# Front of a fused transformer block: warm-up on a cleared tile, context split in halves, value weights loaded earlier

**Trace summary.** One profiled execution on the slowest core, in us unless ns is written; L12 is line 12 of the kernel. 1 busy time (PEld: TensorE's weight loads), 2 busy tenths in 40 slices (PEclk: granted clock), 3 DMA queues, 4 the chain that ended last, 5 costly groups with the idle time before them and its releaser, 6 DMA issues.

```text
span 1696.6 us, 26201 instructions
## 1 busy us (share of the span) xinstructions
PE 1664.6 (98%) x9420; PEld 1446.5 (85%) x9420; DVE 864.3 (51%) x1430; ACT 664.8 (39%) x1789; POOL 690.9 (41%) x505
## 2 busy tenths in 40 slices
PE   8999999999999999999979999989999999999999
PEld 7888888888988888888867887878898888889887
DVE  5544344443443434434453343766656755665675
ACT  6432233222332223322232222565555655555563
POOL 4622343223433244332345433546434553543445
PEclk9999999999999999999989999989999999999999
DMA  5110110101101011011001111010110110100011
GB/s 206 54 53 28 53 53 25 53 28 53 52 25 53 28 53 49 29 42 38 20 25 50 44 46 46 32 57 25 44 38 32 45 38 32 37 32 26 26 51 50
DMA packets 30897, 74.97 MB, mean 44 GB/s; under 512 B 5776, under 2 KB 10256, under 8 KB 30832
## 3 DMA queue, kind: packets, MB, share of 16 engines
q1 hardware_dynamic: 30832, 74.10, 13.0%
HBM read 71.99 MB, written 2.10 MB: 44 GB/s over the span
## 4 chain that ended last, share of the span: by engine, by line
PE 94%; POOL 2%; DVE 2%; ACT 1%; issue 1%; DMA 1%; SPq 0%; DVEq 0%; ACTq 0%
PE banks L55 27%; PE banks L57 27%; PE banks L56 27%; PE banks L469 3%; PE banks L452 3%; PE banks L1515 3%; PE banks L461 2%; PE banks L1522 2%; DMA rawV<-in_x_wV 1%; PE banks L206 0%; POOL rstd L178 0%; DVE resid L1239 0%; ACT xT_hi L215 0%; PE banks L512 0%; DMA g_swapped<-in_l_b 0%
## 5 line engine op out<-in xcount | busy, mean ns | idle before, releaser
L937 POOL TENSOR_TENSOR x_probs<-x_probs,x_inv 128x512 f32<-128x512 f32 x64 | 66.6, 1041 | 462.2 <-DVE x_inv L778 462.2
L1946 POOL TENSOR_TENSOR g_swapped<-g_swapped,rawB 128x512 f32<-128x512 f32 x80 | 103.7, 1299 | 185.1 <-ACT g_swapped L1653 185.1
L631 ACT COPY x_pT<-banks 128x512 f32<-128x512 f32 x64 | 37.5, 588 | 335.9 <-PE banks L461 335.9
L55 PE MATMUL banks<-wtV_hi,cT_lo 128*128 128x256 f32 x512 | 145.2, 284 | 0.0
L57 PE MATMUL banks<-wtV_hi,cT_hi 128*128 128x256 f32 x512 | 144.8, 283 | 0.0
L56 PE MATMUL banks<-wtV_lo,cT_hi 128*128 128x256 f32 x512 | 144.7, 283 | 0.0
L786 DVE COPY x_k<-banks 128x512 f32<-128x512 f32 x60 | 41.5, 692 | 135.6 <-PE banks L57 135.6
L786 DVE COPY x_v<-banks 128x512 f32<-128x512 f32 x60 | 41.5, 692 | 127.7 <-PE banks L57 127.7
L55 PE MATMUL banks<-wtV_hi,g_att_lo 128*128 128x512 f32 x256 | 105.0, 410 | 0.0
L623 ACT ACTIVATE x_probs<-x_probs,x_top 128x128 f32<-128x128 f32 x256 | 99.3, 392 | 13.1 <-DVE x_top L769 13.1
L55 PE MATMUL banks<-xT_hi,wtO_lo 128*128 128x512 f32 x256 | 103.6, 405 | 0.0
(11 more groups left out here) (232 smaller groups left out, 4914.4 us busy)
## 6 DMA issues: line engine op xcount, KB each, us to landing
rawV<-in_x_wV SPq DMA_DIRECT2D x16, 512.0 KB, 3.2
rawO<-in_x_wO SPq DMA_DIRECT2D x16, 512.0 KB, 4.0
rawO<-in_g_wQ SPq DMA_DIRECT2D x16, 512.0 KB, 3.2
rawV<-in_g_wO SPq DMA_DIRECT2D x16, 512.0 KB, 3.2
rawA<-in_x_wA SPq DMA_DIRECT2D x15, 512.0 KB, 4.6
rawB<-in_x_wB SPq DMA_DIRECT2D x15, 512.0 KB, 3.2
rawA<-in_f_gu SPq DMA_DIRECT2D x5, 512.0 KB, 3.2
rawB<-in_f_gu SPq DMA_DIRECT2D x5, 512.0 KB, 3.3
```

The lines of the kernel that those rows point to most:

```text
L55: pe.matmul(out, w[1], x[0], start=start, stop=False)
L937: pool.tensor_tensor(probs[:, part, :], probs[:, part, :], rows, ALU.mult).then_inc(probs_ready, 1)
L1946: pool.tensor_tensor(part, part, sin[:, :].unsqueeze(1).to_broadcast([P, HB, P]), ALU.mult)\
```

**Old kernel.**

| What | Before |
|---|---|
| Time, median of 3 runs | 1695.33 us (1694.77 to 1698.15) |
| Profiled execution: time, span | 1698.51 us, 1696.6 us |
| TensorE busy | 1664.6 us, 98% of the span |
| ScalarE, VectorE, GpSimd busy | 664.8, 864.3, 690.9 us |
| TensorE busy, first 10 us | 5.87 us |
| DMA in the stretch 14 to 18 us | 404 GB/s |
| Cast of 128x1024 on ScalarE, of 128x512 | 1.05 us, 0.61 us |
| Value weights, issue to landing | 9.83 us (from 7.05 us) |

**Computes.**

```python
x = x + _L0_xattn_ref(_layernorm(x, axis=-1), ctx_4096, mask, position_bias, ln_weight, w_q, w_k, w_v, w_out)
x = x + _L0_ffn_ref(_layernorm(x, axis=-1), ...)
x = x + _L1_xattn_ref(_layernorm(x, axis=-1), ctx_4096, ctx_4096, ...)
x = x + _L1_ffn_ref(_layernorm(x, axis=-1), ...)

# in _L0_xattn_ref
h_q = (x @ w_q.T).reshape(b, lq, H, DH)
h_k = (key_value_states @ w_k.T).reshape(b, lk, H, DH)
h_v = (key_value_states @ w_v.T).reshape(b, lk, H, DH)
```

**Modification.** The warm-up is now 12 matmuls of 128 columns on a corner of the norm's tile that GpSimd clears first. The first two chunks of the context are loaded in halves of 512 tokens; all four are cast and subtracted in halves, and the keys of head A wait for each half by itself. The load of the value weights stands ahead of the second load of x, and TensorE waits for their split after the first two turns of x, not before. In the norms, five semaphores become two that count steps. The row's two semaphores are made only where a row is given.

```diff
-        self.stats_done = core.sem(tag + "_stats_done")
-        self.moments_done = core.sem(tag + "_moments_done")
-        self.var_ready = core.sem(tag + "_var_ready")
-        self.rstd_ready = core.sem(tag + "_rstd_ready")
-        self.shift_ready = core.sem(tag + "_shift_ready")
+        self.moment_steps = core.sem(tag + "_moment_steps")
+        self.factor_steps = core.sem(tag + "_factor_steps")
...
     def mean_and_variance(self, dve, b):
-        dve.wait_ge(self.stats_done, b + 1)
-        dve.bn_aggr(self.core.moments[:, b, :], self.core.stats[:, b, :]).then_inc(self.moments_done, 1)
+        dve.wait_ge(self.moment_steps, 2 * b + 1)
+        dve.bn_aggr(self.core.moments[:, b, :], self.core.stats[:, b, :]).then_inc(self.moment_steps, 1)
...
-        WARM = 8
+        WARM = 12
...
             key_half("A")
-            for c in range(DC):
-                sp.dma_start(ctx_raw[c], c4[:, c, :]).then_inc(ctx_in[c], DMA)
+            for n in range(4):
+                part = tok(n % 2 * HB, HB)
+                sp.dma_start(ctx_raw[n // 2][:, part], c4[:, n // 2, part]).then_inc(ctx_in[n], DMA)
+            for c in (2, 3):
+                sp.dma_start(ctx_raw[c], c4[:, c, :]).then_inc(ctx_in[c + 2], DMA)
             key_half("B")
             x_load(0)
             sp.dma_start(ln_w[:, :], io["ln_w"].partition_broadcast(P)).then_inc(ln_in, DMA)
             sp.dma_start(ident[:, :], io["ident"]).then_inc(ident_in, DMA)
+            load("V", 0, True)
             x_load(1)
-            load("V", 0, True)
             x_load(2)
             x_load(3)
             query_half("A")
...
-            def key_chunk(kind, first_bank, c):
+            def key_chunk(kind, first_bank, c, first=False):
                 for half in range(2):
+                    if first:
+                        pe.wait_ge(ctx_hi, 2 * c + half + 1)
+                        pe.wait_ge(ctx_lo, 2 * c + half + 1)
                     x = [s[:, c, half * HALF:(half + 1) * HALF] for s in cT]
...
             def warm(n):
+                pe.wait_ge(power_set, 1)
                 for _ in range(n):
-                    pe.matmul(banks[:, 4, :], wqk("A", 0, 1, 0), wt["A"][0][:, half_of(1)], start=True, stop=True)
+                    pe.matmul(banks[:, 4, 0:P], core.normed[:, 0, 0:P], core.normed[:, 0, 0:P], start=True, stop=True)
 
             def start():
+                warm(WARM)
                 pe.wait_ge(key_hi["A"], 1)
-                warm(WARM)
                 pe.wait_ge(key_lo["A"], 1)
                 for c in range(DC):
-                    pe.wait_ge(ctx_hi, c + 1)
-                    pe.wait_ge(ctx_lo, c + 1)
-                    key_chunk("A", K_A0, c)
+                    key_chunk("A", K_A0, c, True)
                 pe.wait_ge(key_hi["B"], 1)
                 pe.wait_ge(key_lo["B"], 1)
                 for c in range(DC):
                     key_chunk("B", K_B0, c)
                 pe.wait_ge(ident_in, DMA)
-                pe.wait_ge(w_hi["V"], 1)
-                pe.wait_ge(w_lo["V"], 1)
                 for n in range(4):
                     turn_x(2 * n)
                     turn_x(2 * n + 1)
+                    if n == 0:
+                        pe.wait_ge(w_hi["V"], 1)
+                        pe.wait_ge(w_lo["V"], 1)
                     values_of(n, V0 + n)
...
-            def context(c):
-                act.wait_ge(ctx_in[c], DMA)
-                nc.scalar.copy(cT[0][:, c, :], ctx_raw[c]).then_inc(ctx_hi, 1)
+            def context(n):
+                part = tok(n % 2 * HB, HB)
+                act.wait_ge(ctx_in[n if n < 4 else n // 2 + 2], DMA)
+                nc.scalar.copy(cT[0][:, n // 2, part], ctx_raw[n // 2][:, part]).then_inc(ctx_hi, 1)
...
-            def context(c):
-                dve.wait_ge(ctx_hi, c + 1)
-                dve.tensor_tensor(cT[1][:, c, :], ctx_raw[c], f32(cT[0][:, c, :]), ALU.subtract)\
-                    .then_inc(ctx_lo, 1)
+            def context(n):
+                part = tok(n % 2 * HB, HB)
+                dve.wait_ge(ctx_hi, n + 1)
+                dve.tensor_tensor(cT[1][:, n // 2, part], ctx_raw[n // 2][:, part], f32(cT[0][:, n // 2, part]),
+                                  ALU.subtract).then_inc(ctx_lo, 1)
...
+                pool.memset(core.normed[:, 0, 0:P], 0.0).then_inc(power_set, 1)
                 pool.memset(core.power[:, :], -0.5).then_inc(power_set, 1)
                 key_half("A")
                 key_half("B")
-                pool.wait_ge(power_set, 1)
+                pool.wait_ge(power_set, 2)
```

More of the change, by code:

```diff
@@ L153, in __init__ @@
         self.lo_ready = core.sem(tag + "_lo_ready")
-        self.row_in = core.sem(tag + "_row_in")
-        self.row_added = core.sem(tag + "_row_added")
+        if row is not None:
+            self.row_in = core.sem(tag + "_row_in")
+            self.row_added = core.sem(tag + "_row_added")
     def load_row(self, sp):
@@ L164, in statistics @@
         dve.wait_ge(self.complete[0], self.complete[1] + b + 1)
-        dve.bn_stats(core.stats[:, b, :], core.resid[:, b, :]).then_inc(self.stats_done, 1)
+        dve.bn_stats(core.stats[:, b, :], core.resid[:, b, :]).then_inc(self.moment_steps, 1)
     def mean_and_variance(self, dve, b):
-        dve.wait_ge(self.stats_done, b + 1)
-        dve.bn_aggr(self.core.moments[:, b, :], self.core.stats[:, b, :]).then_inc(self.moments_done, 1)
+        dve.wait_ge(self.moment_steps, 2 * b + 1)
+        dve.bn_aggr(self.core.moments[:, b, :], self.core.stats[:, b, :]).then_inc(self.moment_steps, 1)
     def factors(self, pool, b):
@@ L174, in factors @@
         one = slice(b, b + 1)
-        pool.wait_ge(self.moments_done, b + 1)
-        pool.tensor_scalar(core.var_eps[:, one], core.moments[:, b, 1:2], EPS, None, ALU.add).then_inc(self.var_ready, 1)
-        pool.wait_ge(self.var_ready, b + 1)
+        pool.wait_ge(self.moment_steps, 2 * b + 2)
+        pool.tensor_scalar(core.var_eps[:, one], core.moments[:, b, 1:2], EPS, None, ALU.add).then_inc(self.factor_steps, 1)
+        pool.wait_ge(self.factor_steps, 3 * b + 1)
         pool.tensor_tensor(core.rstd[:, one], core.var_eps[:, one], core.power[:, one], ALU.pow)\
-            .then_inc(self.rstd_ready, 1)
-        pool.wait_ge(self.rstd_ready, b + 1)
+            .then_inc(self.factor_steps, 1)
+        pool.wait_ge(self.factor_steps, 3 * b + 2)
         pool.tensor_scalar(core.shift[:, one], core.moments[:, b, 0:1], core.rstd[:, one], -1.0, ALU.mult, ALU.mult)\
-            .then_inc(self.shift_ready, 1)
+            .then_inc(self.factor_steps, 1)
     def add_row(self, pool, b):
@@ L193, in normalise @@
         core = self.core
-        act.wait_ge(self.shift_ready, b + 1)
+        act.wait_ge(self.factor_steps, 3 * b + 3)
         if b >= 2:
@@ L282, in cross_attention_phase @@
         ln_in = sem("s_ln_in")
-        ctx_in = [sem(f"s_ctx_in{n}") for n in range(DC)]
+        ctx_in = [sem(f"s_ctx_in{n}") for n in range(6)]
         ctx_hi = sem("s_ctx_hi")
@@ L681, in start @@
                 key_half("A")
-                for c in range(DC):
-                    context(c)
+                for n in range(2 * DC):
+                    context(n)
                 key_half("B")
@@ L986, in start @@
                 pool.wait_ge(mask_ready, 1)
-                pool.wait_ge(ctx_lo, DC)
+                pool.wait_ge(ctx_lo, 2 * DC)
                 bias(0, 0, True)
```

**Predicted.** TensorE, busy for 98% of the span, was taken as the bound, so front gains reach the end: 0.5 us from keys plus 0.97 us of idle, about 1.4 us, giving 1694.0 us, range 1692.2 to 1696.0.

**After the run.** New time over old: 0.9975, so close to no change.

The changed kernel takes 1692.69 us (median of 13 runs, 1690.49 to 1694.20), the kernel before 1696.24 us beside it (13 runs, 1694.77 to 1698.72). The ratio is 0.9975 with an interval of 0.9967 to 0.9983: by the ratio it is faster by 4.2 us, 2.9 to 5.6 (the two medians are 3.6 us apart). The forecast was 1694.0 us, a gain of 1.4 us, and a chance of 0.07 for a gain of over 0.2%. The profiled execution took 1692.69 us.

A forecast was written before the change was run, and what follows sets the result against it.

The forecast's parts named there:

- What the front gains should reach the end: Whole kernel: TensorE is busy for 98% of the span, so time gained in the front should shorten the total.
- The first key matmul near 5.7 us: Front: with half chunks cast and subtracted in about half the time, keys start about 2 us sooner than 7.71 us.
- The rival: Front: warm-up ends near 4 us, about 12 more matmuls run at 0.43 us, costing 2.4 us: 1696.5 us; no separate chance.
- Head B's low half binds next, near 14.0 us, and the keys gain 0.5 us: Front: second head's key weight limits next; 24 matmuls after its low half end near 19.5 us instead of 20.0.
- The turns no longer wait for the value weights, 0.97 us: End of front: turning x without waiting for the value weights' low half gives back TensorE's idle 0.97 us.
- The sum of 1.4 us: Front: 0.5 us from the keys and 0.97 us of idle before the turns of x, together about 1.4 us.
- Fewer norm semaphores: nothing: Norms: using fewer semaphores was forecast to gain nothing.

**Why the prediction was wrong.**

The main cause of the measured gain is not in the front. The change makes TensorE's program 37 instructions longer ahead of the grouped phase's loop, and at that place the loop's second pass finds its 1,754 instructions still loaded: the instruction queue moves no packet between 1340 and 1440 us. At the old place it loads them again: 7 or 8 packets in that stretch, 42 or 43 against 34 in all, and TensorE waits 2.8 to 3.2 us at the jump back. With the old front and 37 more instructions alone, waits long satisfied and put where TensorE idles, the kernel runs in 1693.44 us, a ratio to before of 0.9981 (0.9972 to 0.9989), 3.2 us. With the new front, its warm-up written as 3 matmuls of 512 columns so that the loop is back at its old place, the ratio is 0.9996 (0.9987 to 1.0005), 0.7 us.

- *"What the front gains should reach the end"*, and nothing else: this is the step that failed, by what it left out. The prediction took the program behind the front to be the same work shifted in time, and put any other effect there at nothing without a reason. The operations are the same, but not their place in the program. The front's gain did carry: the lead of the changed kernel stays at 2.1 us from the front up to 1277 us. Then it is 5.6 us at 1385 us, behind the jump. The missing term measured 3.2 us, more than twice the whole gain of 1.4 us that was forecast. That 1692.69 us still lies in the forecast range, 1692.2 to 1696.0, is luck, as the range was not drawn for such a term.
- *The first key matmul near 5.7 us*: it came at 6.07 us (7.71 before). Right in kind. Apart from short waits the keys also ran at a spacing of 0.23 us from 6.38 us on, where before they stood 0.43 us apart up to 10.27 us. The rival, a warm-up that ends near 4 us and a late rise of the rate, did not come: the 12 short matmuls ran as 24 rows and ended at 5.68 us (0.99 + 4.69), and TensorE then idled at most 0.39 us ahead of a key matmul.
- *Head B's low half binds next, near 14.0 us, and the keys gain 0.5 us*: the mechanism was right, the size off. The low half ended at 13.23 us (11.87 + 1.36), since the eight half casts did not delay the cast of B: ScalarE was waiting for the loads of the context anyway, so that cast started at 11.18 us against 11.19 before, and the subtraction took 1.36 us in place of 1.82. The last key matmul started at 18.68 us in place of 19.63, a gain of 0.95 us.
- *The turns no longer wait for the value weights, 0.97 us*: about right. The low half of those weights was ready at 18.74 us (16.34 + 2.40), and the turn started 0.23 us behind the last key matmul, where it had been 1.36 us. With the load and the wait put back, TensorE waited 1.93 us and turned x at 21.40 us.
- *The sum of 1.4 us*: for the front itself it was about right. In the first pair of traces the front gave 2.08 us. But the old front itself differs between executions: its three traces turned x at 20.99, 20.37 and 20.21 us, and the new front's three at 18.91, 19.29 and 19.40 us (the last with the rewritten warm-up). The means, 20.52 and 19.20 us, are 1.3 us apart. With the loop at its old place the times do not resolve the front: 0.7 us, with an interval from a gain of 2.2 us to a loss of 0.8 us. With satisfied waits ahead of the loop, so that it is kept with either front, the new front ran in 1691.25 us (7 runs) and the old one in 1693.44 us (12 runs). The means of these runs are 1.7 us apart, with a 95% interval of 0.5 to 2.9 us.
- *Fewer norm semaphores: nothing*: the lead at the first turn of the next norm (869.04 us before, 866.97 after) is 2.07 us, what it was in the front, and 2.00 us at 1102 us, behind the norm after that. No run took this part alone.

The Trainium skill's page "Runtime: NRT & Kernel Launch", in "Instruction fetch mechanics", has a memory of 128 KiB or 2048 instructions for TensorE, refilled in 16 KiB blocks of 256. It also says that a taken branch to code outside the window of blocks held forces a fetch before execution goes on. The packets of some 16 KB agree, and so do the waits at the jump with 7 or 8 packets in the stretch around it. The same section of the Trainium skill puts that window at two pages. For TensorE the measurement decides against two: at the new place the jump back over 1,754 instructions, nearly seven such blocks, drew no packet.

What stays open is where exactly the border lies, and why the old place falls on the wrong side of it. Three places were tried: from 4797 the loop loads again, from 4834 and 4874 it does not.

**What to carry to other kernels.**

Here a loop of 1,754 TensorE instructions cost 3.2 us more at one place in the program than 37 instructions further, so an edit ahead of a long loop can change the loop's time without touching it. When a gain or loss is larger than the edited stage can give, compare the start of the same operation along both traces until the lead jumps, then look at the instruction queue's packets and at "issue" waits at the loop's head. To judge the edit itself, hold the loop's place: put satisfied waits where the engine idles anyway, or take as many instructions out.

**What the runs showed of the hardware that was not expected.**

A loop that is kept loads no code between its passes: the first phase's loop makes 14 passes, and between 200 and 750 us no packet comes on the instruction queue in any trace.

Executions with the same work differ by some us through TensorE's clock. The view by stretches (us, busy time of each engine, granted clock, DMA) of 1100 to 1200 us, for the changed kernel and for the one with the loop 40 instructions further:

```profile
1100.00:1200.00 100.00, 93.22 (x501) 80.76 (x500) 64.47 (x94) 60.40 (x173) 52.07 (x37) 0.95 0.12 40
```

```profile
1100.00:1200.00 100.00, 93.19 (x516) 80.84 (x515) 66.14 (x96) 62.20 (x175) 53.89 (x38) 0.98 0.12 40
```

In both, TensorE waits 3.7 us for the first queries of the grouped phase in this stretch; with the mean granted clock at 0.95 the trace has 501 matmuls, at 0.98 it has 516. The lower mean is time spent at 1.2 GHz in place of 2.4. Ahead of it the same scores start at 1100.36 and 1100.43 us, behind it at 1131.80 and 1129.17 us. The two traces' spans are 1690.9 and 1688.3 us, though the second one's front was 0.38 us later (19.29 against 18.91 us). So single profiled spans can't be compared to a microsecond here; the starts of the same operations, followed along both traces, show where a difference arises.
